# A gated recurrence with a quantized feed-forward: bias add later, start-up operations reordered, weights' preparation dealt out anew

**Profile.** One profiled execution on the slowest core, in us unless ns is written; L12 is line 12 of the kernel. 1 busy time (PEld: TensorE's weight loads), 2 busy tenths in 40 slices (PEclk: granted clock), 3 DMA queues, 4 the chain that ended last, 5 costly groups with the idle time before them and its releaser, 6 DMA issues.

```text
span 403.3 us, 16598 instructions
## 1 busy us (share of the span) xinstructions
PE 370.6 (92%) x5841; PEld 329.8 (82%) x5931; DVE 343.7 (85%) x1317; ACT 259.8 (64%) x692; POOL 209.3 (52%) x681
## 2 busy tenths in 40 slices
PE   5699899999999999999999999999999999998842
PEld 2588789899898999998998999999999998996421
DVE  4368798899998999999999999999999999988681
ACT  2276566677667666676677677666676677665532
POOL 2327666555566555565555656555655555544200
PEclk9889999999999999999999999999999999999685
DMA  7901012334342242333333323223434332211312
GB/s 264 388 14 42 2 42 67 67 83 80 80 68 69 69 53 69 80 82 80 80 83 80 80 66 71 64 60 67 82 80 80 82 54 54 30 43 26 65 43 65
DMA packets 54034, 30.83 MB, mean 76 GB/s; under 512 B 36416, under 2 KB 52928, under 8 KB 53568
## 3 DMA queue, kind: packets, MB, share of 16 engines
q1 hardware_dynamic: 53088, 28.46, 29.5%
q10 hardware_dynamic: 864, 1.31, 1.0%
HBM read 17.17 MB, written 4.19 MB: 53 GB/s over the span
## 4 chain that ended last, share of the span: by engine, by line
PE 77%; issue 5%; DVE 5%; POOL 4%; ACT 4%; DMA 3%; SPq 1%; another core or an unknown queue 1%; POOLq 0%; DVEq 0%
PE z_bank L890 26%; PE z_bank L942 13%; PE front L920 7%; PE down_bank L1038 7%; PE z_bank L976 6%; PE front L935 6%; PE u_bank L1022 5%; PE g_bank L1022 3%; DMA bo_sb<-bo 2%; POOL kept_lo L234 2%; PE front L987 1%; POOL kept L226 1%; ACT state L378 1%; PE g_bank L1000 1%; ACT silu L453 1%
## 5 line engine op out<-in xcount | busy, mean ns | idle before, releaser
L226 POOL TENSOR_TENSOR kept<-state,scaled_gate 128x32 f32<-128x32 f32 x223 | 59.1, 265 | 119.9 <-ACT state L378 118.7
L378 ACT ACTIVATE state<-z_bank 128x32 f32<-128x32 f32 x256 | 50.5, 197 | 94.5 <-PE z_bank L890 90.2
L890 PEld LDWEIGHTS z_bank<-kept_hi,a_part 128*128 128x128 f16 x2040 | 83.1, 96 | 22.2 <-DVE kept_hi L641 9.0
L890 PE MATMUL z_bank<-kept_lo,a_part 128*128 128x16 f16 x2040 | 90.6, 170 | 2.4 <-POOL kept_lo L234 1.7
L890 PE MATMUL z_bank<-kept_hi,a_part 128*128 128x16 f16 x2040 | 89.3, 170 | 3.6 <-DVE kept_hi L641 1.8
L890 PEld LDWEIGHTS z_bank<-kept_lo,a_part 128*128 128x128 f16 x2040 | 68.6, 96 | 9.4 <-POOL kept_lo L234 3.2
L234 POOL TENSOR_TENSOR kept_lo<-kept,kept_hi 128x32 f16<-128x32 f32 x223 | 57.8, 259 | 27.9 <-DVE kept_hi L641 14.6
L641 DVE TENSOR_TENSOR kept_hi<-state,scaled_gate 128x32 f16<-128x32 f32 x255 | 49.3, 193 | 19.4 <-ACT state L378 15.6
L1038 PE MATMUL down_bank<-w_q,hq_t 128*128 128x256 bf16 x256 | 57.8, 279 | 8.0 <-DVE x_out L831 4.1
L453 ACT ACTIVATE silu<-g_bank,gu_step 128x512 f32<-128x512 f32 x64 | 44.0, 688 | 16.9 <-remote 12.8
L774 DVE TENSOR_TENSOR h<-silu,u_bank 128x256 f32<-128x256 f32 x128 | 53.1, 417 | 1.2 <-ACT h_round L461 0.6
(11 more groups left out here) (93 smaller groups left out, 712.8 us busy)
## 6 DMA issues: line engine op xcount, KB each, us to landing
x_in<-x SPq DMA_DIRECT2D x32, 128.0 KB, 2.2
ctx_in<-ctx_t SPq DMA_DIRECT2D x32, 128.0 KB, 2.5
x_res<-x SPq DMA_DIRECT2D x32, 128.0 KB, 2.1
out<-x_out SPq DMA_DIRECT2D x32, 128.0 KB, 1.7
w_f<-w_gate SPq DMA_DIRECT2D x1, 1024.0 KB, 8.0
w_f<-w_up SPq DMA_DIRECT2D x1, 1024.0 KB, 9.5
w_f<-w_down SPq DMA_DIRECT2D x1, 1024.0 KB, 10.9
hq_t<-hq SPq DMA_TRANSPOSE x32, 3.2
```

Of the source, the lines that this page charges most:

```text
L226: ops.tensor_tensor(kept[:, :, :], state_before(eng, tile, s), scaled_gate[tile % 2][:, :, s, :], ALU.mult).then_inc(kept_done[s], 1)
L378: nc.scalar.activation(state[tile % 2][:, :, s, :], z[tile % 2][:, :, s, :], ACT.Tanh, scale=z_scale).then_inc(state_done[s], 1)
L890: last = nc.tensor.matmul(z[tile % 2][:, n, s, :], a_part[part][:, k, n * P:(n + 1) * P], kept_part[:, k, :], start=False, stop=True, skip ...
```

**Timings so far.**

| | before |
|---|---|
| median of 3 runs | 405.31 us (405.14 to 405.92) |
| the profiled execution: time, span | 405.41 us, 403.3 us |
| TensorE matmul busy | 370.6 us (92%) |
| VectorE busy | 343.7 us (85%) |
| ScalarE busy | 259.8 us (64%) |
| GpSimd busy | 209.3 us (52%) |
| chain that ended last | PE 77%, issue 5%, VectorE 5%, GpSimd 4%, ScalarE 4%, DMA 3% |

**Reference program.**

```python
def step(carry, xs):                      # 256 steps, batch 16, width 256
    r, state = carry
    r = decay * r + kt * vt               # k = v = ctx_1024
    retained = (qt * r).reshape(B, D)     # q = layernorm(x)
    inp = retained @ Wi.T + bi
    gate = sigmoid(inp @ Wg.T + bg)
    blended = gate * state + (1.0 - gate) * inp
    state = tanh(blended @ A.T + inp @ Bm.T)
    out = state @ Wo.T + bo
x = x + outs
# feed-forward, inner width 1024, on layernorm(x):
#   _weight_quant: scale = 1/clip(mean|w|, 1e-5); wq = clip(round(w*scale), -1, 1)/scale
#   _act_quant:    scale = 127/clip(max|x| per row, 1e-5); round and clip
x = x + bitlinear(silu(bitlinear(h, w_gate)) * bitlinear(h, w_up), w_down)
```

**Patch.** GpSimd's first two additions of `bo` move from ahead of the norm of tile 1 to the end of phase 0, and the load of `w_down` is issued before that of `bo`. VectorE's operations of the first phases are written out in another order, with `retained(0)` ahead of the units of A and of the statistics of tile 1; ScalarE squares tile 1's context after `input(0)` instead of before it. The sum of one piece goes from VectorE to ScalarE. The lower clamp becomes part of ScalarE's cast (Relu with a bias of 1 - MAGIC), and VectorE trims the bf16 result from above and subtracts 1. Rounds, casts and sums get other places. Three `kept`/`kept_lo` pairs go from GpSimd to VectorE. Several `keep_up` matmuls are dropped or made shorter.

```diff
-SUM_AT = {(0, 0): 0, (0, 1): 2, (0, 2): 3, (0, 4): 4, (0, 6): 5}
-SUM_ON_VECTOR_AT = {(0, 0): 1}
-TOTAL_AT = {(0, 1): 0, (0, 4): 1, (0, 7): 2}
-CAST_AT = {(1, 0): 0, (1, 1): 1, (1, 2): 2, (1, 6): 3, (2, 1): 4, (2, 6): 5}
+SUM_AT = {(0, 0): 0, (0, 1): 1, (0, 2): 2, (0, 4): 3, (1, 1): 4, (1, 6): 5}
+TOTAL_AT = {(0, 2): 0, (0, 5): 1, (1, 7): 2}
+CAST_AT = {(0, 6): 0, (1, 0): 1, (1, 2): 2, (1, 4): 3, (2, 1): 4, (2, 2): 5}
...
+    (0, 3): (("round", 0),), (0, 5): (("round", 1),), (0, 7): (("trim", 0),),
+    (1, 0): (("trim", 1),), (1, 1): (("round", 2),), (1, 3): (("round", 3), ("trim", 2)), (1, 5): (("trim", 3),),
+    (2, 1): (("round", 4),), (2, 3): (("round", 5),), (2, 5): (("trim", 4),), (2, 7): (("trim", 5),),
 }
+MEAN_BEFORE = {(0, 3): 0, (0, 7): 1, (2, 1): 2}
+KEPT_ON_VECTOR = {(0, 5), (1, 1), (2, 1)}
...
+            sp.dma_start(w_f32[2][:, :], w_down).then_inc(ffn_w[2], 16)
             sp.dma_start(bo_sb[:, :], bo.to_broadcast([P, DIM])).then_inc(bo_loaded, 16)
             load_residual(0)
             load_residual(1)
-            sp.dma_start(w_f32[2][:, :], w_down).then_inc(ffn_w[2], 16)
...
-                add_bias(p + 1)
+                if p > 0:
+                    add_bias(p + 1)
...
+                if p == 0:
+                    add_bias(0)
+                    add_bias(1)
...
-                act.wait_ge(w_clamped, piece + 1)
-                nc.scalar.activation(w_half(w_q, piece // 2, piece % 2), w_half(w_f32, piece // 2, piece % 2), ACT.Copy,
-                                     bias=-MAGIC).then_inc(w_ready, 1)
+                act.wait_ge(w_rounded, piece + 1)
+                act.wait_ge(pool_const, 1)
+                nc.scalar.activation(w_half(w_q, piece // 2, piece % 2), w_half(w_f32, piece // 2, piece % 2), ACT.Relu,
+                                     bias=past_least[:, 0:1]).then_inc(w_raised, 1)
...
-                if (tile, s) == (-1, 3):
+                if (tile, s) == (-1, 6):
                     act.wait_ge(a_unit_done, 1)
...
+            square(0)
+            halve_bias()
...
-                square(p + 2)
+                if p not in (-2, -1, 0):
+                    square(p + 2)
                 input(p + 1)
+                if p == -1:
+                    square(1)
...
+                if p == 0:
+                    square(2)
...
-                    nc.vector.tensor_scalar(w, w, MAGIC - 1.0, MAGIC + 1.0, ALU.max, ALU.min).then_inc(w_clamped, 1)
+                if what == "trim":
+                    w = w_half(w_q, m, n % 2)
+                    dve.wait_ge(w_raised, n + 1)
+                    nc.vector.tensor_scalar(w, w, 2.0, 1.0, ALU.min, ALU.subtract).then_inc(w_ready, 1)
...
-            for p in range(FIRST_PHASE, END_PHASE):
...
+            norm_stats(0, 1)
+            norm_mean(0, 1)
+            carry_over(0)
+            scan(0)
+            retained(0)
+            find_units()
+            norm_stats(1, 1)
+            norm_mean(1, 1)
+            carry_over(1)
+            make_units()
+            scan(1)
+            candidate(0)
+            retained(1)
+            clamp_z(0)
+            split_a()
+            norm_stats(2, 1)
+            norm_mean(2, 1)
+            carry_over(2)
+            kept_high(0, 1)
+            scan(2)
+            for p in range(0, END_PHASE):
...
             def inner_product(tile, weights, banks, done, n, k):
                 if -2 <= tile < 0:
-                    keep_up(HALF)
+                    keep_up(DIM)
...
             def down_block(tile, j):
-                if -5 <= tile < -2:
-                    keep_up(DIM)
...
-            for n in range(8):
+            for n in range(6):
                 keep_up(HALF)
```

More of the change, by code:

```diff
@@ L40 @@
 MAGIC_16 = MAGIC + F16_BITS
-SUM_AT = {(0, 0): 0, (0, 1): 2, (0, 2): 3, (0, 4): 4, (0, 6): 5}
-SUM_ON_VECTOR_AT = {(0, 0): 1}
-TOTAL_AT = {(0, 1): 0, (0, 4): 1, (0, 7): 2}
-CAST_AT = {(1, 0): 0, (1, 1): 1, (1, 2): 2, (1, 6): 3, (2, 1): 4, (2, 6): 5}
+SUM_AT = {(0, 0): 0, (0, 1): 1, (0, 2): 2, (0, 4): 3, (1, 1): 4, (1, 6): 5}
+TOTAL_AT = {(0, 2): 0, (0, 5): 1, (1, 7): 2}
+CAST_AT = {(0, 6): 0, (1, 0): 1, (1, 2): 2, (1, 4): 3, (2, 1): 4, (2, 2): 5}
 WEIGHTS_AT = {
[L48 to L51, removed]
-}
+    (0, 3): (("round", 0),), (0, 5): (("round", 1),), (0, 7): (("trim", 0),),
+    (1, 0): (("trim", 1),), (1, 1): (("round", 2),), (1, 3): (("round", 3), ("trim", 2)), (1, 5): (("trim", 3),),
+    (2, 1): (("round", 4),), (2, 3): (("round", 5),), (2, 5): (("trim", 4),), (2, 7): (("trim", 5),),
+}
+MEAN_BEFORE = {(0, 3): 0, (0, 7): 1, (2, 1): 2}
+KEPT_ON_VECTOR = {(0, 5), (1, 1), (2, 1)}
 FIRST_PHASE, END_PHASE = -3, TILES + 5
@@ L103, in gated_recurrence_ffn @@
         rstd = [sb(f"rstd{n}", [P, 1]) for n in (1, 2)]
-        zero, minus_mean = sb("zero", [P, 1]), sb("minus_mean", [P, 1])
+        zero, minus_mean, past_least = sb("zero", [P, 1]), sb("minus_mean", [P, 1]), sb("past_least", [P, 1])
         xn = sb("xn", [P, DIM])
@@ L160, in gated_recurrence_ffn @@
         stored = sems("stored", 2)
[L161 to L164, removed]
+        pool_const, ident_zero, ident_done, zeroed, mask_done = (
+            sem(n) for n in ("pool_const", "ident_zero", "ident_done", "zeroed", "mask_done"))
+        a_max_done, a_spread_done, a_shared, a_power_done, a_unit_done, a_high_done, a_part_done = (
+            sem(n) for n in ("a_max_done", "a_spread_done", "a_shared", "a_power_done", "a_unit_done",
                              "a_high_done", "a_part_done"))
[L166 to L171, removed]
+        z_inverse_done, z_limit_done, bg_halved = (
+            sem(n) for n in ("z_inverse_done", "z_limit_done", "bg_halved"))
+        w_summed, w_totalled, w_joined, w_meaned, w_scaled, w_rounded, w_raised, w_ready = (
+            sem(n) for n in ("w_summed", "w_totalled", "w_joined", "w_meaned", "w_scaled", "w_rounded",
+                             "w_raised", "w_ready"))
         squared, carried, scanned = sem("squared"), sem("carried"), sem("scanned")
@@ L221, in kept_full @@
         def kept_full(eng, ops, tile, s):
-            if not steps_taken(tile, s):
+            if not steps_taken(tile, s) or (ops is nc.gpsimd and (tile, s) in KEPT_ON_VECTOR):
                 return
@@ L335, in _ @@
             nc.gpsimd.memset(zero[:, :], 0.0)
+            nc.gpsimd.memset(past_least[:, :], 1.0 - MAGIC)
             nc.gpsimd.memset(ones[:, :], 1.0).then_inc(pool_const, 1)
@@ L383, in input @@
                     return
-                if tile == 0:
-                    act.wait_ge(small_w, 32)
-                    nc.scalar.activation(bg_half[:, :], bg_sb[:, :], ACT.Copy, scale=0.5).then_inc(bg_halved, 1)
                 after(act, wi_done, tile)
@@ L392, in input, with halve_bias @@
                                      bias=bi_sb[:, 1:2]).then_inc(inp_done, 1)
+            def halve_bias():
+                act.wait_ge(small_w, 32)
+                nc.scalar.activation(bg_half[:, :], bg_sb[:, :], ACT.Copy, scale=0.5).then_inc(bg_halved, 1)
             def square(tile):
@@ L473, in sum_weights @@
                 act.wait_ge(ffn_w[m], 16)
[L474 to L477, removed]
+                if piece:
+                    act.wait_ge(w_summed, piece)
                 nc.scalar.activation(abs_junk[:, :], w_half(w_f32, m, half), ACT.Abs,
-                                     accum_out=w_abs_sum[:, piece:piece + 1]).then_inc(w_summed[m], 1)
+                                     accum_out=w_abs_sum[:, piece:piece + 1]).then_inc(w_summed, 1)
             def cast_weights(piece):
-                act.wait_ge(w_clamped, piece + 1)
-                nc.scalar.activation(w_half(w_q, piece // 2, piece % 2), w_half(w_f32, piece // 2, piece % 2), ACT.Copy,
-                                     bias=-MAGIC).then_inc(w_ready, 1)
+                act.wait_ge(w_rounded, piece + 1)
+                act.wait_ge(pool_const, 1)
+                nc.scalar.activation(w_half(w_q, piece // 2, piece % 2), w_half(w_f32, piece // 2, piece % 2), ACT.Relu,
+                                     bias=past_least[:, 0:1]).then_inc(w_raised, 1)
             def prepare(tile, s):
-                if (tile, s) == (-1, 3):
+                if (tile, s) == (-1, 6):
                     act.wait_ge(a_unit_done, 1)
@@ L543, in set_up @@
             def set_up():
-                nc.vector.memset(decay_mask[:, :, :, :], 0.0).then_inc(mask_zero, 1)
-                nc.vector.memset(r_run[:, :, :, STEPS:STEPS + 1], 0.0).then_inc(r_zero, 1)
-                dve.wait_ge(mask_zero, 1)
+                nc.vector.memset(decay_mask[:, :, :, :], 0.0).then_inc(zeroed, 1)
+                nc.vector.memset(r_run[:, :, :, STEPS:STEPS + 1], 0.0).then_inc(zeroed, 1)
+                dve.wait_ge(zeroed, 2)
                 dve.wait_ge(decay_loaded, 16)
@@ L553, in set_up @@
                 dve.wait_ge(mask_done, KB)
-                dve.wait_ge(r_zero, 1)
             def find_units():
@@ L570, in make_units @@
```

(72 more changed lines are left out.)

**After the run.** The edit hardly moved the run time (-0.46%).

| | before | after |
|---|---|---|
| median of 20 runs each | 405.79 us (405.07 to 407.26) | 403.84 us (402.42 to 405.75) |
| ratio after/before, 95% interval | | 0.9954 [0.9942, 0.9966] |
| the profiled execution: time, span | 405.41 us, 403.3 us | 403.56 us, 401.5 us |
| TensorE matmul, VectorE busy | 370.6, 343.7 us | 368.0, 342.4 us |
| ScalarE, GpSimd busy | 259.8, 209.3 us | 261.5, 205.5 us |

The change made the kernel faster by 0.46%, about 2.0 us. The forecast was 398.8 us (395.5 to 402.5): right in its direction, wrong in its size, and the time lies outside its range.

A forecast was written before the change was run, and what follows sets the result against it. The prediction took the kernel as a recurrence bound by TensorE's order. It summed 3.97 + 2.0 - 0.6 = 5.4 us off the start, plus 1.1 us net in tiles 0 and 1, and forecast 398.8 us (395.5 to 402.5).

The forecast's parts named there:

- The wait behind the bias add: In the start, TensorE's 3.97 us stand for tile 1's norm, queued behind GpSimd's first bias add, should go.
- The early product with r: In the start, tile 0's product with r comes first on VectorE, about 2.0 us earlier, with its chain behind it.
- the 0.6 us back: In the start, tile 1's product with r ahead of clamping z gives about 0.6 us back.
- Off the first state, and off the end: The 5.4 us off the first state also come off the end, since the recurrence follows from there.
- 1.1 us gained net: In tiles 0 and 1, cheaper trims and one sum off VectorE, against more ScalarE work, gain 1.1 us net.
- Tile 2 taken as steady: Tiles follow every 10.9 us from 48.83 us on, untouched by the change; all six clamps counted in tiles 0 and 1.
- The strongest way to the other side: Fewer keep-up matmuls halve the clock through the start and tiles 0 and 1, ending at 407 us; slower overall: chance 0.04.

**Why the prediction was right about the start and wrong about the end.**

The main cause of the outcome: the new start put the first state 6.51 us earlier, and 4.45 us of that were given back in tiles 0 to 2, where the weights are prepared. Of these, 3.85 us stand in four intervals in which three trims and one cast, as dealt out anew, made VectorE and ScalarE wait for each other in front of the state chain. With those three trims moved a few places down VectorE's order, and the last cast moved behind its round, the same work took 398.64 us; the changed kernel takes 403.84. The kernel before took 405.79.

- **The wait behind the bias add: right.** The forecast held that moving the add would free the norm of tile 1 and with it TensorE. Before, TensorE stood 3.97 us for tile 1's normed input; after, 0.20 us.
- **The early product with r: right, a little short.** The forecast put the first state 5.4 us earlier: 3.97 us for the wait, 2.0 for the product, and 0.6 back for tile 1's product with r. It came 6.51 us earlier, at 15.40 us. The product came 2.14 us earlier (6.04 instead of 8.18), but the 0.6 us back didn't show: from tile 1's transposes to the first state it took 3.28 us instead of 3.78. The granted clock reads 1.00 over that stretch and 0.65 over the one before, so this part may be the clock's doing; no run isolates it. How much the start gave is in part chance: in the kernels of the experiments the first state fell anywhere from 14.05 to 15.74 us.
- **"Off the first state, and off the end": held only where nothing new stood in between.** From tile 3 to the last tile the lead moves from 2.06 us to 1.67, so the steady part does pass most of a lead on. With trims and cast put apart the lead was 6.17 us at the first state, 6.29 at tile 3 and 6.02 at the last tile.
- **"1.1 us gained net" in tiles 0 and 1: the step that failed.** The forecast counted the work: six clamps of 0.75 us became trims of 0.43 us, one sum of 1.21 us left VectorE, ScalarE got one more. Those sizes are about right (the cast grew too, from 1.05 to 1.14 us). It didn't look at which engine had to have done what before each place. Before, round and clamp both ran on VectorE and the cast came later on ScalarE: nothing came back to VectorE. After, a piece goes from VectorE's round to ScalarE's cast and back to VectorE's trim, and three of the trims stand so close behind their casts that VectorE waits 0.84, 2.67 and 0.84 us; the last cast, in tile 2, waits 1.25 us for its round. The state chain queues behind these four, and the intervals between states there grew by 3.85 us together. The sign of the term was wrong: in tiles 0 and 1, 3.15 us were lost where 1.1 were forecast as gained.
- **Tile 2 taken as steady: failed too.** The forecast put all six clamps in tiles 0 and 1 and counted nothing for tile 2. One clamp stood in tile 2 already before (50.46 us), and after the change two rounds, two casts and two trims stand there. Tile 2 lost 1.30 us, as much as its one interval at the last cast grew.

The count of the work alone was not far off: with trims and cast put apart, tiles 0 and 1 took 25.97 us against 26.71 before, 0.74 us gained, while tile 2 took 11.85 against 11.23. That this kernel's 398.64 us lie beside the 398.8 of the forecast is in part luck, as its start gave 6.17 us instead of 5.4, and tiles 0 to 2 only 0.12 instead of 1.1.

The line of the waits on VectorE between 15 and 60 us (for what, us in total, times, longest) that says it in one row, in the kernel after:

```profile
DVE w_q L628 <- ACT w_q L488: 4.4, 3, 2.7
```

and the one on ScalarE, the cast that stands one step ahead of the round it needs:

```profile
ACT w_q L488 <- DVE w_f L624: 1.2, 1, 1.2
```

With trims and cast apart neither row is there. With the trims alone moved later the kernel took 399.20 us, with the cast alone moved behind its round 402.56 us; of the two only the trims' gain is well clear of the spread between executions.

That `kept_hi` starts only behind the trim and the scan that stand ahead of it in VectorE's order, though its state was long ready, is the trace's own showing (trim 31.54, scan 31.89, `kept_hi` 32.55, for a state made at 30.28). The Trainium skill, page TensorE: Matmul & The Clock Gate, section Architectural detail, says the same as a rule: the queues of ScalarE and VectorE are strict first in, first out. The trace agrees.

The strongest way to the other side that the forecast named, a clock that falls with fewer keep-up matmuls, did happen in part: 10.2 us at half clock in the first 60 us, against 6.8 before, though in the changed kernel none of it lay ahead of the first state. It was not the main cause. The four intervals that grew at trims and cast read a granted clock of 1.00. With all keep-up matmuls put back as they were the clock was full from 17.7 to 24.5 us, the wait of 2.67 us at the trim stayed, and the kernel took 403.04 us, 0.8 us less. With the cast alone moved, 17.0 us stood at half clock and the kernel took 402.56 us. The Trainium skill, same page, section What's actually happening, gives TensorE two clock levels, 1.2 and 2.4 GHz; the trace agrees, with a granted clock of 0.50 from 17.5 to 24.3 us in the changed kernel and 1.00 from 17.7 to 24.5 us with the keep-ups back.

What stays open: what the clock's fall cost the changed kernel in all. Where TensorE was busy throughout, 72 matmuls that took 4.61 us at full clock took 6.16 us at a granted clock of 0.59, in two kernels with the same program up to there. But the kernels differ in when the clock falls, and the 0.8 us between the kernel with the keep-ups back and the changed kernel are hardly clear of the spread. What the three `kept` pairs on VectorE cost or gave isn't known alone either.

**What to carry to other kernels.**

When a cheaper operation is split over two engines, count the hand-overs, not only the durations: an operation that waits for another engine holds up everything behind it in its own engine's fixed order, and the price is that of whatever on the critical chain stands behind it. Put at least one step of the chain between a hand-over and its answer, and check for each place that what it needs comes earlier in the other engine's order: the same work in other places was worth 5.2 us here, more than twice the whole gain of the change. A lead won at the start is worth only what the next crowded stretch lets through, so read that stretch before the lead is counted to the end.

**What the runs showed that was not expected.**

An earlier first state doesn't always help the states that follow. With only the trims moved later the first state came at 14.26 us, 1.48 us earlier than with trims and cast moved (15.74), but VectorE then stood 1.92 us for the input of tile 3, and that interval between states grew from 1.90 to 2.78 us. VectorE went on at 19.1 to 19.7 us behind that load, whenever the first state came: in the changed kernel after 0.67 us of waiting, with trims and cast moved after 0.99, with the keep-ups back after 2.06, and with only the trims moved after 1.92:

```profile
19.18 0.43 DVE L659 BATCH_NORM_STATS2 stats<-x_in 128x6 f32<-128x256 f32 x1 [1.92 <-DMA x_in<-x]
```

And where the clock falls is not fixed by the program: the changed kernel and the three that differ from it only in the places of trims and casts, and so are alike up to the last step of tile 0, had their first half-clock stretch begin at 17.5, 18.1, 18.6 and 22.4 us, and last from 3.4 to 10.2 us.

The start itself has two lengths, too: tile 0's eight f32 input products took 2.05 us in the changed kernel and with trims and cast moved (first state at 15.40 and 15.74 us), but 1.13 us in the four other kernels (14.05 to 14.26 us), with the keep-ups back and without. The granted clock reads 1.00 over that stretch in the changed kernel, with trims and cast moved and with the keep-ups back. What sets the two lengths apart is open.
